# Router logits taken as eight extra columns of two existing products, in a fused attention and mixture-of-experts kernel

**Profiler page.** One profiled execution on the slowest core, in us unless ns is written; L12 is line 12 of the kernel. 1 busy time (PEld: TensorE's weight loads), 2 busy tenths in 40 slices (PEclk: granted clock), 3 DMA queues, 4 the chain that ended last, 5 costly groups with the idle time before them and its releaser, 6 DMA issues.

```text
span 366.1 us, 6999 instructions
## 1 busy us (share of the span) xinstructions
PE 297.4 (81%) x2258; PEld 258.0 (70%) x2258; DVE 274.3 (75%) x1040; ACT 163.1 (45%) x361; POOL 208.7 (57%) x228
## 2 busy tenths in 40 slices
PE   3968989898989898997669999999999999980000
PEld 2746757777777687764448999999999999970000
DVE  7858868979898989896697777777777777757570
ACT  1642354737383737432324555555655555530000
POOL 3000047547777777777777776777677675556000
PEclk9998999999999999999899999999999999995555
DMA  7799999302121212110032122333233334261999
GB/s 187 213 353 401 393 423 410 122 33 87 54 74 45 72 44 70 32 56 23 20 81 76 41 58 68 96 103 105 87 91 97 94 98 132 78 265 36 386 351 295
DMA packets 38627, 52.59 MB, mean 144 GB/s; under 512 B 5238, under 2 KB 31958, under 8 KB 36544
## 3 DMA queue, kind: packets, MB, share of 16 engines
q1 hardware_dynamic: 31936, 41.43, 33.3%
q0 software_dynamic: 6656, 10.72, 9.1%
HBM read 22.95 MB, written 33.16 MB: 153 GB/s over the span
## 4 chain that ended last, share of the span: by engine, by line
PE 69%; DVE 16%; DMA 4%; ACT 3%; issue 3%; POOL 1%; SPq 1%; POOLq 0%; DVEq 0%
PE bank L709 31%; PE bank L548 4%; PE bank L504 4%; PE bank L496 3%; DMA pair_late<-shares 3%; PE bank L529 3%; PE bank L511 3%; PE bank L566 3%; PE bank L751 3%; DVE top_idx L1070 2%; PE bank L717 2%; PE bank L479 2%; PE bank L538 2%; PE bank L556 2%; PE bank L486 1%
## 5 line engine op out<-in xcount | busy, mean ns | idle before, releaser
L440 POOL DMA_INDIRECT places<-xs,spot x128 | 125.7, 982 | 90.7 <-DVE spot L1118 53.2
L459 POOL DMA_INDIRECT shares<-yo,row_tokens x80 | 79.7, 996 | 36.3 <-DMA shares<-yo,row_tokens 14.3
L1284 DVE SCALAR_TENSOR_TENSOR hid_lo<-bank,hid_hi 128x512 fp32r<-128x512 f32 x80 | 55.1, 691 | 19.2 <-ACT hid_hi L919 18.1
L919 ACT ACTIVATE hid_hi<-bank 128x512 fp32r<-128x512 f32 x80 | 47.9, 598 | 18.1 <-PE bank L709 13.2
L709 PE MATMUL bank<-hid_hi,w_hi 128*128 128x256 f32 x160 | 48.5, 303 | 0.1
L709 PE MATMUL bank<-rt_hi,w_hi 128*128 128x256 f32 x160 | 48.4, 303 | 0.0
L709 PE MATMUL bank<-hid_lo,w_hi 128*128 128x256 f32 x160 | 45.2, 283 | 0.0
L709 PE MATMUL bank<-rt_lo,w_hi 128*128 128x256 f32 x160 | 45.2, 283 | 0.0
L709 PE MATMUL bank<-hid_hi,w_lo 128*128 128x256 f32 x160 | 45.2, 282 | 0.0
L709 PE MATMUL bank<-rt_hi,w_lo 128*128 128x256 f32 x160 | 45.2, 282 | 0.0
L926 ACT COPY yt<-bank 128x256 f32<-128x256 f32 x40 | 14.9, 373 | 43.2 <-PE bank L709 43.2
(11 more groups left out here) (157 smaller groups left out, 640.9 us busy)
## 6 DMA issues: line engine op xcount, KB each, us to landing
shares<-zeros SPq DMA_DIRECT2D x8, 1024.0 KB
places<-empty SPq DMA_DIRECT2D x8, 720.0 KB, 9.8
rows<-places SPq DMA_DIRECT2D x40, 144.0 KB, 2.2
xs<-in_L_attn_x_dram SPq DMA_DIRECT2D x8, 512.0 KB, 4.7
pair_early<-shares SPq DMA_DIRECT2D x4, 1024.0 KB, 5.5
pair_late<-shares SPq DMA_DIRECT2D x4, 1024.0 KB, 8.7
out_dram<-xs SPq DMA_DIRECT2D x8, 512.0 KB, 6.1
w<-L_ffn_experts_inter_dram SPq DMA_DIRECT2D x8, 256.0 KB, 8.4
```

The lines of the kernel that those rows point to most:

```text
L440: g.indirect_dma_start(out=places, out_offset=bass.IndirectOffsetOnAxis(ap=spot[:, b.n, k, t:t + 1], axis=0), in_=xs[:, b.n, t, :], in_off ...
L459: g.indirect_dma_start(out=shares, out_offset=bass.IndirectOffsetOnAxis(ap=row_tokens[:, c % KEPT, k:k + 1], axis=0), in_=yo[:, c % KEPT, ...
L919: f(hid_hl[0][:, v, 2 * h:2 * h + 2, :].rearrange("p i n -> p (i n)"), bank[2 + 2 * v + h][:], ACT.Relu).then_inc(h_hi_ready, 1)
L1284: v.scalar_tensor_tensor(out=lo, in0=bank[2 + 2 * w + h][:], scalar=0.0, in1=hi.bitcast(F32), op0=ALU.max, op1=ALU.subtract).then_inc(h_lo ...
```

**Old kernel.**

| what | us |
|---|---|
| time, median of 3 (lowest to highest) | 376.29 (375.32 to 379.08) |
| the profiled execution's own time | 368.09 |
| its span | 366.1 |
| first product of the experts begins at | 195.1 |
| from one sequence to the next in the middle of the first stage (two uses of L992 at 80.03 and 98.83) | 18.80 |

**Reference program.**

```python
x = x + attention(layernorm(x), w_qkv, w_out)      # 16 heads of 8, feature map elu + 1, no softmax
#   k' = elu(k)+1, q' = elu(q)+1, kv = k'^T v, out = (q' kv) / (q' . sum k'), then out @ w_out.T
h = layernorm(x)
logits  = h @ W_router.T + b_router                 # 8 experts
weights = softmax(logits); top 2 of 8 are kept
# each expert takes the first 1280 tokens that chose it
hmid = relu(tokens_e @ experts_inter[e])            # 128 -> 512
x = x + scatter_add(weight * (hmid @ experts_out[e]))
```

**Change tried.** The router sees `rstd1 * (x1 - mean) Wr`, and x1 = x + o w_out. The part from x comes out of the K product: `w_t[:, 1]` has the centred router weight as eight more columns, and what the normalised x gives is scaled back by the spread of x. The part from o comes out of the output product: `w_t[:, 3]` has `w_out Wr` as eight more columns. Both are copied out of PSUM by ACT and added on DVE. x1 is no longer turned, and `turn_x1`, `keep_x1t` and `route` are gone. 136 columns per tile do not fit four to a bank, so K, phi(K), g, y and the residual work in three groups of 3, 3 and 2 tiles. `AHEAD` goes from 2 to 3, and the order of each engine's work is written anew.

```diff
-    AHEAD = 2
+    AHEAD = 3
+    PARTS = ((0, 3), (3, 6), (6, 8))
+    DE = D + E
-        w_t = sb("w_t", [P, 4, P])
-        wr_t = sb("wr_t", [P, E])
+        w_t = sb("w_t", [P, 4, DE])
# PE
-            def make_k(s, c):
-                pe.wait_ge(xt_ready[c], s.n + 1)
...
-                for k in range(TC):
-                    ins = mm(b[:, k * P:(k + 1) * P], xt[:, c, k * P:(k + 1) * P], w_t[:, 1, :],
+            def make_k(s, q):
+                first, end = PARTS[q]
+                if q < CH:
+                    pe.wait_ge(xt_ready[q], s.n + 1)
...
+                plus_one(by_tile(b, q))
+                for k in range(first, end):
+                    ins = mm(by_tile(b, q)[:, k - first, :], xt[:, k // TC, k % TC * P:(k % TC + 1) * P], w_t[:, 1, :],
...
+            def make_y(s, q):
+                first, end = PARTS[q]
+                if q < CH:
+                    pe.wait_ge(ot_ready[q], s.n + 1)
+                if q == 0:
+                    wait(pe, places_read, s.n)
...
+                else:
+                    pe.wait_ge(x1_ready, s.n * NP + q)
+                for k in range(first, end):
+                    ins = mm(by_tile(b_y, q)[:, k - first, :], ot[:, k // TC, k % TC * P:(k % TC + 1) * P], w_t[:, 3, :],
...
-            def turn_x1(s, c):
-            def route(s, c):
...
+            def route_out():
+                mm(b_y[:, E:2 * E], w_raw[:, 3, :], w_t[:, 1, P:DE], start=True, stop=True).then_inc(out_routed, 1)
# PE, order of a step (the expert weights' parts left out)
-                do(turn_g, 1); do(turn_x1, 2, 1); do(route, 2, 0); do(make_kv, 1); do(route, 2, 1); do(make_o, 1, 0)
-                do(turn_x, 0, 0); do(make_k, 0, 0); do(make_o, 1, 1); do(turn_x, 0, 1); do(turn_o, 1, 0)
-                do(positions, 2); do(make_q, 0, 0); do(make_k, 0, 1); do(make_y, 1, 0); do(turn_o, 1, 1)
-                do(make_g, 0, 0); do(make_y, 1, 1); do(make_q, 0, 1); do(make_g, 0, 1); do(turn_x1, 1, 0)
+                do(turn_x, 0, 0); do(turn_g, 1); do(make_k, 0, 0); do(make_kv, 1); do(turn_x, 0, 1)
+                do(make_o, 1, 0); do(make_k, 0, 1); do(make_o, 1, 1); do(turn_o, 1, 0); do(positions, 2)
+                do(make_q, 0, 0); do(make_y, 1, 0); do(make_k, 0, 2); do(turn_o, 1, 1); do(make_g, 0, 0)
+                do(make_y, 1, 1); do(make_g, 0, 1); do(make_q, 0, 1); do(make_y, 1, 2); do(make_g, 0, 2)
# ACT
+            def exp_k(s, q):
...
+                nc.scalar.copy(logit_k[:, first:end, :], by_tile(k_bank(s, q), q)[:, :, D:DE]).then_inc(k_logits, 1)
...
+                f(kx[:, first:end, :], by_tile(k_bank(s, q), q)[:, :, 0:D], ACT.Exp, bias=minus_one[:]).then_inc(k_exp, 1)
+            def keep_y_logits(s, q):
...
+                nc.scalar.copy(logit_y[:, first:end, :], by_tile(b_y, q)[:, :, D:DE]).then_inc(y_logits, 1)
-            def keep_x1t(s, c):
# DVE
+                v.tensor_tensor(spread_x[:, s.u, :], r[:, 4, TILES:2 * TILES], r[:, 8, TILES:2 * TILES],
+                                ALU.mult).then_inc(spread_x_set, 1)
+            def residual(s, q):
+                first, end = PARTS[q]
+                dve.wait_ge(y_logits, s.n * NP + (q + 1))
+                part = xs[:, s.n, first:end, 0:D]
+                v.tensor_tensor(part, by_tile(b_y, q)[:, :, 0:D], part, ALU.add).then_inc(x1_ready, 1)
...
+            def logits_of_x(s):
...
+                v.tensor_tensor(logit_x[:, s.u], logit_k[:], wide(spread_x[:, (s.n - AHEAD) % 2, :]), ALU.mult).then_inc(x_logits, 1)
# in choose
-                v.tensor_tensor(logit[:], b_y[:, 0:TILES * WIDE * E].rearrange("p (t e) -> p t e", e=WIDE * E)[:, :, 0:E],
-                                wide(ln[:, s.u, 8, 0:TILES]), ALU.mult).then_inc(logits_kept, 1)
+                v.tensor_tensor(logit[:], logit_y[:], logit_x[:, s.u], ALU.add).then_inc(logits_kept, 1)
...
+                ch.link(v.tensor_tensor(logit[:], logit[:], wide(ln[:, s.u, 8, 0:TILES]), ALU.mult))
# DVE, order of a step (the expert weights' parts and the first statistics left out)
-                do(mask_kv, 1); do(choose, 2); do(normalise_o, 1, 0); do(weigh, 2); do(phi_k, 0, 0)
-                do(find_places, 2); do(normalise_o, 1, 1); do(residual, 1, 0); do(phi_q, 0, 0)
-                do(phi_k, 0, 1); do(residual, 1, 1); do(spread, 1); do(phi_q, 0, 1); do(newton, 1)
+                do(mask_kv, 1); do(choose, 2); do(phi_k, 0, 0); do(normalise_o, 1, 0); do(weigh, 2)
+                do(phi_k, 0, 1); do(normalise_o, 1, 1); do(find_places, 2); do(phi_q, 0, 0)
+                do(residual, 1, 0); do(phi_k, 0, 2); do(residual, 1, 1); do(phi_q, 0, 1)
+                do(logits_of_x, 0); do(residual, 1, 2); do(spread, 1); do(newton, 1)
```

More of the change, by code:

```diff
@@ L190, in moe_layer @@
         w2_hl = [sb(f"w2_{h}", [P, E, IB, D], F32R) for h in ("hi", "lo")]
-        with nc.sbuf_tensor("x1t", [P, CH, 512], F32) as x1t:
+        with nc.sbuf_tensor("logit_k", [P, TILES, E], F32) as logit_k, \
+                nc.sbuf_tensor("logit_y", [P, TILES, E], F32) as logit_y, \
+                nc.sbuf_tensor("logit_x", [P, 2, TILES, E], F32) as logit_x, \
+                nc.sbuf_tensor("spread_x", [P, 2, TILES], F32) as spread_x, \
+                nc.sbuf_tensor("either", [P, TILES, E], F32) as either:
             pass
@@ L245, in moe_layer @@
         phik_ready, phiq_ready = sem("phik_ready"), sem("phiq_ready")
-        g_half, g_made, g_kept, g_turned, gt_kept, kv_made, kvn_ready = (
-            sem(s) for s in ("g_half", "g_made", "g_kept", "g_turned", "gt_kept", "kv_made", "kvn_ready"))
+        g_part, g_kept, g_turned, gt_kept, kv_made, kvn_ready = (
+            sem(s) for s in ("g_part", "g_kept", "g_turned", "gt_kept", "kv_made", "kvn_ready"))
         o_made, o_chain, o_ready = sem("o_made"), sem("o_chain"), sem("o_ready")
@@ L252, in moe_layer @@
         y_made, x1_ready = sem("y_made"), sem("x1_ready")
[L254 to L257, removed]
+        k_logits, y_logits, x_logits, logits_kept, shifted, exps, mask_ready, places_read = (
+            sem(s) for s in ("k_logits", "y_logits", "x_logits", "logits_kept", "shifted", "exps", "mask_ready", "places_read"))
         choose_chain, weigh_chain, place_chain = (
@@ L280, in moe_layer, with k_bank, by_tile, of_x @@
         o_bank = [b_o0, b_o1]
-        def k_bank(s, c):
-            return b_o0 if c == 1 and isinstance(s.n, int) and s.n == 0 else b_k
+        def k_bank(s, q):
+            return (b_k, b_o0, b_o1)[q] if isinstance(s.n, int) and s.n == 0 else b_k
+        def by_tile(b, q):
+            return b[:, 0:(PARTS[q][1] - PARTS[q][0]) * DE].rearrange("p (k n) -> p k n", n=DE)
+        def of_x(s, r):
+            return ln[:, (s.n - AHEAD) % 2, r, TILES:2 * TILES]
         b_t = [b_t0, b_t1]
@@ L502, in make_q, with make_g @@
                 wait(pe, phiq_ready, s.n * CH + c)
[L503 to L508, removed]
+                plus_one(b_q[:].rearrange("p (k n) -> p k n", n=P))
+                mm(b_q[:], w_t[:, 0, 0:P], xt[:, c, :], start=False, stop=True).then_inc(q_made, 1)
+            def make_g(s, q):
+                pe.wait_ge(phik_ready, s.n * NP + (q + 1))
+                if q == 0:
                     wait(pe, kvn_ready, s.n)
[L510 to L513, removed]
+                for k in range(*PARTS[q]):
+                    ins = mm(b_g[:, 0:D + 1], phik[:, k, :], xn[:, s.u, k, :], start=(k == 0), stop=(k == TILES - 1))
+                ins.then_inc(g_part, 1)
             def turn_g(s):
@@ L539, in turn_o @@
                 ins.then_inc(o_turned[c], 1)
-            def make_y(s, c):
-                pe.wait_ge(ot_ready[c], s.n + 1)
-                if c == 0:
+            def make_y(s, q):
+                first, end = PARTS[q]
+                if q < CH:
+                    pe.wait_ge(ot_ready[q], s.n + 1)
+                if q == 0:
                     wait(pe, places_read, s.n)
-                else:
-                    pe.wait_ge(x1_ready, s.n * CH + 1)
-                for k in range(TC):
-                    ins = mm(b_y[:, k * P:(k + 1) * P], ot[:, c, k * P:(k + 1) * P], w_t[:, 3, :],
+                    if isinstance(s.n, int) and s.n == 0:
+                        pe.wait_ge(out_route_kept, 1)
+                else:
+                    pe.wait_ge(x1_ready, s.n * NP + q)
+                for k in range(first, end):
+                    ins = mm(by_tile(b_y, q)[:, k - first, :], ot[:, k // TC, k % TC * P:(k % TC + 1) * P], w_t[:, 3, :],
@@ L620, in head @@
                 make_k(a, 1)
+                make_k(a, 2)
+                route_out()
                 make_q(a, 0)
                 make_g(a, 0)
+                make_g(a, 1)
                 make_q(a, 1)
-                make_g(a, 1)
+                make_g(a, 2)
                 turn_x(b, 0)
@@ L629, in head @@
                 make_kv(a)
+                make_k(b, 0)
                 make_o(a, 0)
-                make_k(b, 0)
+                make_k(b, 1)
                 make_o(a, 1)
@@ L651, in step @@
```

(143 more changed lines are left out.)

143 lines of the change are left out of this document (65 added, 78 removed).

**Predicted.** DVE was to set the first stage's pace in place of PE: 16.9 us of work plus gaps, 17.8 us a sequence instead of 18.8. Over about seven periods, 376.3 - 7.5 is 368.8 us, range 363.5 to 375.5.

**Effect.** Slower: a run takes 9.1% more time than it did.

The changed kernel takes 406.22 us (median of 10; 401.2 to 413.64). The kernel before, run on the same chips beside it, takes 373.85 us (median of 10; 368.86 to 379.08). The ratio is 1.091, with a 95% interval of 1.084 to 1.098. Some executions of either kernel are over 1.5% slower than its fastest, and the ratios here leave these out, while the medians and the profiled execution after (408.67 us, beside one of 368.09 us before) do not. The profiled execution of the changed kernel has a span of 406.6 us.

What follows compares the result with a forecast made beforehand.

Steps and rivals of the forecast that it cites:

- 2.8 us of turns and router products leave the chain of waits; PE stops setting the pace: First stage, each middle sequence: both turns of x1 and both router products go; PE's load falls to about 14.5 us.
- DVE gains 0.8 us a sequence: First stage: 0.1 us for each extra piece of phi(K) and residual, 0.6 us for three small operations.
- DVE's waits for PE, 1.5 us a sequence, mostly close, and short gaps of 0.8 to 1.0 us stay: First stage: most of DVE's idle time waiting for PE closes, giving 17.8 us a sequence instead of 18.8.
- the two waits named: DVE's waits for PE before the residual and before the places, 1.5 us together; most of that should close.
- ACT, at 10.2 of 18 us, stays off the path: First stage: ACT trades two copies for six small operations and does not hold up the chain.
- The strongest way to the other side: Each hand-over of y's bank leaves DVE waiting 0.5 us more and PE's clock drops: 380 us; slower by over 1%, 0.12.
- About seven sequences carry the gain: First stage: 1.0 us saved over about seven periods, 7 us; the entry to the experts may add 0.5 us.

**Why the prediction was wrong.**

The main cause: the change gave every engine a new order, in which PE has to stand several times in each sequence, and its clock then falls to a half (granted clock 0.50, 1.2 of 2.4 GHz) for much of the work behind the pauses. The changed kernel takes 406.2 us against 373.9 before. With spare products, which nobody reads, put into PE's pauses and no order changed, it takes 392.6 us: 12 to 14 of the lost 32 us came back with the clock. With four places in the orders of ACT and DVE mended as well it takes 382.5 us, another 10 us. Mending two of those four without holding the clock gave 409.3 us (402.1 to 409.9), nothing beyond the noise.

Point by point:

- *2.8 us of turns and router products leave the chain of waits; PE stops setting the pace.* They left, but the step from there to time is wrong. The kernel before with this work taken out but for one router product, its order untouched, takes 372.0 us, ratio 1.002 (0.996 to 1.008). At full clock PE's load of a sequence falls by 2.1 us, from 17.2 to 15.1, and the sequence only from 18.8 to 18.3 us; DVE is still busy for 16.05 us of it. And with less to do PE's clock does not hold as well: the next sequence ran at 0.83 and took 20.4 us, and over whole executions the clock was 0.911 to 0.932, against 0.918 to 0.951 in the kernel before. So in the old kernel part of the work that was to be saved was also what held the clock.
- *DVE gains 0.8 us a sequence.* About right: 17.09 us for 16.29 in the profile, and 16.8 us in the kernels with spare products.
- *DVE's waits for PE, 1.5 us a sequence, mostly close, and short gaps of 0.8 to 1.0 us stay.* This is the step that failed. DVE's idle time went from 2.55 to 6.8 us a sequence. Of the two waits named, the one before the places did close (0.8 to 0.2 us), but the one before the residual grew (0.7 to 1.3), and new ones came: 2.4 us for the product that comes of g, and 1.7 us before phi(Q). (The sum was a little low from the start: 2.55 less 1.5 leaves 1.05 us of gaps even where both waits close.) The prediction added up busy times for the engine with the most work, and took it that an engine with slack would be there in time. It never walked the new order: the copy of g (the product of phi(K) with x) was put behind the rough root on ACT (its first estimate of one over the spread), which waits for the last statistics of DVE. PE stood 3.07 us for that copy, DVE then 2.43 us for PE.
- *ACT, at 10.2 of 18 us, stays off the path.* Its busy time stayed small, 10.3 us of a sequence of 23.9. But what an in-order engine costs is what stands behind its waits: it stood 2.4 us in front of work that PE needed.
- *The strongest way to the other side: y's bank handed over three times, and the clock dropping now and then; 380 us.* The clock was named, and priced far too low: it was at 0.79 in a sequence of the middle, which cost 2.7 us of the 5.1 us lost in each (21.2 us a sequence with the clock held, 23.9 without). The hand-overs of y, named beside it, are small: the wait ahead of the residual grew from 0.7 to 1.3 us a sequence, where 0.5 us for each of three was named.
- *About seven sequences carry the gain.* The entry was left out of the sum. 16.7 us were lost by the time the second sequence's places were ready, and some 5 us of these came back by holding the clock there (87.7 us for 92.4; in the other kernels without spare products there it was 90.4 to 95.0, so the size is not exact).

That PE's clock can be lost once for each turn of a loop is also told by the Trainium skill, in "TensorE: Matmul & The Clock Gate", section "HAM oscillation — how this bites in real kernels": there a wait for a transfer that comes back with every tile throttles PE each time, and the work after it starts cold. The trace of the changed kernel agrees, with a wait for another engine: 3.07 us of standing in the sequence shown, then 0.50 for about six us, and PE's waits for this copy came to 18.4 us in six sequences. One cure given there is to arrange the loop so that PE stays busy; here the orders mended for that without spare products merely moved the pauses (23.9 to 24.0 us a sequence still, at clocks of 0.79 and 0.78), and only with spare products did the clock hold.

What stays open: the last 10 us over the kernel before, which the best of these kernels still has, most of them in the first two sequences. The difference between 19.9 and 18.8 us a sequence at full clock goes with 0.5 us more of DVE work and 0.6 us more of its waiting. The spare products may themselves be a large part of it: up to 240 us the chain of waits of the best of these kernels runs over them for 23.3 us, against 3.0 us in the kernel before and 3.3 in the changed one, and PE is busy for 19.4 of the 19.9 us. Fewer of them with the mended orders were not tried. Nor was any part of the change tried in the old order but the saving: what three pieces in place of two halves, or statistics three sequences ahead in place of two, cost by themselves is not known.

**What to carry to other kernels.**

When a change rewrites the order of engines that work through one queue each, do not add up busy times; walk one period of the new order, and for every wait ask what stands behind it that another engine needs. Work taken off PE in a stage where it waits for DVE need not be time gained: first see what PE will do in its place, because a pause can cost more than itself. Here 3.07 us of standing was followed by about six us of work at the half clock. An edit of order that gives nothing may only be waiting for the clock: try it once with spare products in the gaps before it is thrown away, and then see whether the spare products have come onto the chain of waits themselves.

**What the runs showed of the hardware.**

- The clock can fall without a long pause. With two edits of order in the changed kernel, PE stood for 1.45 us, worked for 1.25, stood for 1.70 and had been at work again for about one us when the granted clock fell from 1.00 to 0.50; a third pause, of 1.02 us, came right behind. Ten windows of 1 us in a row then read 0.50, though PE was busy throughout in nine of them.
- The same order can run at two paces in one execution. With the rough root moved behind the copies on ACT, two sequences took 21.3 and 21.5 us at clocks of 0.92 and 0.83, and the two after them 23.9 us each at 0.79, with the same work.
- Spare products can pay where PE would stand anyway: 19 more of 512 columns in a sequence of the changed kernel, its order untouched, brought it from 23.9 to 21.2 us and the clock from 0.79 to 1.00.
